# ACT converts one chunk further ahead, with a different start and a different tail, in a graph layer with LayerNorm

## The diff under test

ACT converts chunk 2hf+5 and 2hf+6 after the copy of half hf, so that six chunks (0 to 5) are turned before half 2 and the first turn of a half finds its mask made in the half before. The loads of bias and weights go from SyncE's queue to ACT's. The first chunk is loaded, converted, turned and evacuated in two pieces; half 1 is multiplied by quarters, with the projection of half 0 between them. PSUM is split into three banks for h and three for turned chunks (two and four before). In the tail VectorE looks for other values (`find_others`) before it finishes half 13, the sum of each last quarter is taken apart from its measuring, and VectorE alone finishes the last quarter. GpSimd computes the negated mean before the power. Semaphore declarations and changed lines of the general path are left out of the diff.

```diff
--- before.py
+++ after.py
@@ -31,8 +31,8 @@
     NMASK = 4
     NMT = 6
     NTOTAL = 3
-    NBANK = 2
-    NTP = 4
+    NBANK = 3
+    NTP = 3
     NY = 2
     BANK = 512
     EPS = 1e-5
...
@@ -163,10 +168,10 @@
         def convert_chunk(slot, done):
             nc.scalar.activation(mask[:, slot % NMASK], adj_sb[:, slot % NADJ], ACT.Copy, saturate=False).then_inc(done, 1)
 
-        def turn_words(slot, bank, done):
+        def turn_words(slot, bank, tiles, done):
             words = mask[:, slot].bitcast(fp32).rearrange("p (o k j) -> p o j k", o=O, j=J)
             for j in range(J):
-                for o in range(O):
+                for o in tiles:
                     place = (j * O + o) * P
                     last = nc.tensor.transpose(tp_ps[:, bank, place:place + P], words[:, o, j], identity[:, :])
             last.then_inc(done, 1)
@@ -174,6 +179,10 @@
         def evacuate(bank, place, done):
             nc.vector.tensor_copy(maskT[:, place].rearrange("k j o p e -> k (j o p e)").bitcast(u32),
                                   tp_ps[:, bank].bitcast(u32)).then_inc(done, 1)
+
+        def evacuate_tile(bank, place, o, done):
+            nc.vector.tensor_copy(maskT[:, place, :, o].rearrange("k j p e -> k j (p e)").bitcast(u32),
+                                  tp_ps[:, bank].bitcast(u32).rearrange("k (j o p) -> k j o p", j=J, o=O)[:, :, o]).then_inc(done, 1)
 
         def part_products(part, x_slot, slot, places, bank):
             n = (places.stop - places.start) * O * P
@@ -213,6 +222,12 @@
                                                scale[:, slot, s:s + 1], ALU.subtract, ALU.mult)
             last.then_inc(done, by)
 
+        def bank_of(hf, c=0):
+            return (hf + 2 if hf > 1 else 2 * hf) % NBANK if c == 0 else (bank_of(hf) + c) % NBANK
+
+        def tp_bank(u, o=0):
+            return (u + 1) % NTP if u > 0 else o
+
         block = ctx.enter_context(nc.Block())
 
         @block.sync
@@ -228,17 +243,14 @@
                     sp.wait_ge(biased, b - NX + 1)
                 load_x(sp, b, b % NX, x_loaded[b % NX])
 
-            load_unit(0)
+            for o in range(O):
+                sp.dma_start(adj_sb[:, 0, o * N:(o + 1) * N], adj_p[0, 0][:, o * N:(o + 1) * N]).then_inc(first_loaded[o], 16)
             load_batch(0)
-            load_unit(1)
-            sp.dma_start(bias_sb[:, :], bias.unsqueeze(0).to_broadcast([P, D])).then_inc(bias_loaded, 16)
-            load_unit(2)
-            sp.dma_start(w_sb[:, 0, :], weight[0]).then_inc(weights_loaded, 16)
-            for u in range(3, UNITS):
+            for u in range(1, UNITS):
                 load_unit(u)
                 if u == 3:
                     load_batch(1)
-                if u % CH == 1 and u // CH + 1 < B:
+                if u > 1 and u % CH == 1 and u // CH + 1 < B:
                     load_batch(u // CH + 1)
             for b in range(LAST):
                 sp.wait_ge(normed, CH * (b + 1))
@@ -249,7 +261,7 @@
             store(sp, LAST, LAST, HALF[0], stored)
             for c in range(2):
                 sp.wait_ge(normed, CH * LAST + 3 + c)
-                sp.wait_ge(act_normed, CH * LAST + 3 + c)
+                sp.wait_ge(act_normed, CH * LAST + 3)
                 store(sp, LAST, LAST, QUARTER[2 + c], stored)
 
             sp.wait_ge(flag_ready, 1)
@@ -299,9 +311,9 @@
                 if b >= 2:
                     pool.wait_ge(normed, CH * (b - 1))
                     pool.wait_ge(act_normed, CH * (b - 1))
-                row_scales(b % 2, tiles, scaled, by)
                 nc.gpsimd.tensor_scalar(minus_mean[:, b % 2, tiles], mean_var[:, b % 2, tiles, 0], -1.0, 0.0,
                                         ALU.mult, ALU.add).then_inc(negated, by)
+                row_scales(b % 2, tiles, scaled, by)
                 pool.wait_ge(scaled, count)
                 pool.wait_ge(negated, count)
                 nc.gpsimd.tensor_tensor(shift[:, b % 2, tiles], minus_mean[:, b % 2, tiles], scale[:, b % 2, tiles],
@@ -321,8 +333,9 @@
                     fine(b + 1)
                     bias_on(b + 1)
                 scales_half(2 * b)
-            for c in range(2):
-                scales(LAST, QUARTER[2 + c], 2 * (HALVES - 1) + c + 1, 1)
+            scales(LAST, QUARTER[2], 2 * (HALVES - 1) + 1, 1)
+            pool.wait_ge(var_ready, 2 * HALVES)
+            row_scales(LAST % 2, QUARTER[3], scaled, 1)
 
             pool.wait_ge(flag_ready, 1)
             again = pool.value_load(flag[0:1, 0:1], min_val=0, max_val=P)
@@ -340,7 +353,7 @@
         @block.scalar
         def _(act):
             def convert(u):
-                act.wait_ge(adj_loaded[u % NADJ], 16 * (u // NADJ + 1))
+                act.wait_ge(adj_loaded[u % NADJ], 16 * (u // NADJ + (1 if u % NADJ else 0)))
                 if u >= NMASK:
                     act.wait_ge(turned, u - NMASK + 1)
                 convert_chunk(u, masked)
@@ -349,14 +362,14 @@
                 act.wait_ge(multiplied, 2 * (hf + 1))
                 if hf >= 2:
                     act.wait_ge(projected, 2 * (hf - 1))
-                nc.scalar.copy(h_sb[:, hf % 2].rearrange("d t p -> d (t p)"), h_ps[:, hf % NBANK]).then_inc(h_copied, 2)
+                nc.scalar.copy(h_sb[:, hf % 2].rearrange("d t p -> d (t p)"), h_ps[:, bank_of(hf)]).then_inc(h_copied, 2)
 
             def copy_quarter(hf, c):
                 act.wait_ge(multiplied, 2 * hf + c + 1)
                 if hf >= 2:
                     act.wait_ge(projected, 2 * (hf - 1))
                 nc.scalar.copy(h_sb[:, hf % 2, QUARTER[c]].rearrange("d t p -> d (t p)"),
-                               h_ps[:, (hf + c) % NBANK, 0:O * P]).then_inc(h_copied, 1)
+                               h_ps[:, bank_of(hf, c), 0:O * P]).then_inc(h_copied, 1)
 
             def finish(b, tiles, count, by):
                 act.wait_ge(shifted, count)
@@ -368,25 +381,36 @@
             def finish_half(hf):
                 finish(hf // 2, range(HT * (hf % 2) + 1, HT * (hf % 2) + HT, O), 2 * (hf + 1), 2)
 
-            for u in range(NMASK):
-                convert(u)
-            for hf in range(HALVES - 1):
-                if hf == 0:
-                    copy_quarter(0, 0)
-                    copy_quarter(0, 1)
-                else:
-                    copy_half(hf)
-                if 2 * hf + NMASK < UNITS:
-                    convert(2 * hf + NMASK)
-                if hf >= 1:
-                    finish_half(hf - 1)
-                if 2 * hf + NMASK + 1 < UNITS:
-                    convert(2 * hf + NMASK + 1)
+            act.dma_start(bias_sb[:, :], bias.unsqueeze(0).to_broadcast([P, D])).then_inc(bias_loaded, 16)
+            act.dma_start(w_sb[:, 0, :], weight[0]).then_inc(weights_loaded, 16)
+            for o in range(O):
+                act.wait_ge(first_loaded[o], 16)
+                nc.scalar.activation(mask[:, 0, o * N:(o + 1) * N], adj_sb[:, 0, o * N:(o + 1) * N],
+                                     ACT.Copy, saturate=False).then_inc(masked if o == O - 1 else first_masked, 1)
+            convert(1)
+            convert(2)
+            copy_quarter(0, 0)
+            convert(3)
+            copy_quarter(0, 1)
+            convert(4)
+            convert(5)
+            copy_quarter(1, 0)
+            copy_quarter(1, 1)
+            convert(6)
+            convert(7)
+            finish_half(0)
+            convert(8)
+            for hf in range(2, HALVES - 1):
+                copy_half(hf)
+                if 2 * hf + 5 < UNITS:
+                    convert(2 * hf + 5)
+                finish_half(hf - 1)
+                if 2 * hf + 6 < UNITS:
+                    convert(2 * hf + 6)
             copy_quarter(HALVES - 1, 0)
             copy_quarter(HALVES - 1, 1)
             finish_half(HALVES - 2)
-            for c in range(2):
-                finish(LAST, (HT + O * c + 1,), 2 * (HALVES - 1) + c + 1, 1)
+            finish(LAST, (HT + 1,), 2 * (HALVES - 1) + 1, 1)
 
             act.wait_ge(flag_ready, 1)
             again = act.value_load(flag[0:1, 0:1], min_val=0, max_val=P)
@@ -403,14 +427,23 @@
         def _(dve):
             nc.vector.memset(seen[:, :], 0).then_inc(collected, 1)
 
+            def collect(u):
+                dve.wait_ge(collected, u + 1)
+                nc.vector.tensor_tensor(seen[:, :], seen[:, :], tp_ps[:, tp_bank(u)].bitcast(u32),
+                                        ALU.bitwise_or).then_inc(collected, 1)
+
+            def collect_first(o, done):
+                words = seen[:, :].rearrange("k (j o p) -> k j o p", j=J, o=O)[:, :, o]
+                nc.vector.tensor_tensor(words, words,
+                                        tp_ps[:, o].bitcast(u32).rearrange("k (j o p) -> k j o p", j=J, o=O)[:, :, o],
+                                        ALU.bitwise_or).then_inc(done, 1)
+
             def empty_bank(u):
                 dve.wait_ge(turned, u + 1)
                 if u >= NMT:
```

(72 more changed lines are left out.)

## What the kernel has to compute

```python
# x: (8, 1024, 128) f32; adj: (8, 1024, 1024) int32, here 0 or 1
B, N, D_IN, D_OUT, R = (8, 1024, 128, 128, 4)
rel_ids = jnp.arange(1, weight.shape[0] + 1, dtype=relation.dtype)
masks = (relation[None] == rel_ids[:, None, None, None]).astype(x.dtype)
h = jnp.einsum('rbnm,bmd->rbnd', masks, x)      # relation is adj
y = jnp.einsum('rbnd,rdo->bno', h, weight)
out = _layernorm(x + y + bias, axis=-1)
```

## Baseline

| what | before |
|---|---|
| time, median of 3 runs | 154.64 us |
| the profiled execution: its own time, its span in the profile | 155.23 us, 152.6 us |
| PE busy, share of the span | 123.6 us, 81% |
| DVE / ACT / POOL busy | 85.2 / 83.2 / 68.3 us |
| from 45.45 to 53.70 us (one half): PE, DVE, ACT, POOL busy | 7.52, 5.01, 5.08, 3.24 us |
| DMA rate, 29.0 to 53.7 us; 53.7 to 119.7 us | 417 to 421 GB/s; 299 GB/s |
| PE idle until ACT's mask was there | 17.2 us in 14 waits, the longest 7.7 us |
| granted clock of TensorE, mean of the span | 0.984 |

### Its profile

The page is one execution under the profiler, slowest core; times in us unless marked ns, Lnnn a source line. Parts: engine busy times, 40 slices in busy tenths (PEclk is TensorE's granted clock), DMA queues, the critical chain, the costliest instruction groups (busy, mean ns, idle before and its releaser), DMA issues.

```text
span 152.6 us, 2160 instructions
## 1 busy us (share of the span) xinstructions
PE 123.6 (81%) x690; PEld 73.8 (48%) x690; DVE 85.2 (56%) x265; ACT 83.2 (55%) x83; POOL 68.3 (45%) x80
## 2 busy tenths in 40 slices
PE   0079759989898989898998989898989899898800
PEld 0056637455463636363745546363636373567600
DVE  1170363838565656657393846565655739385851
ACT  3553754482828385665748282838466674812311
POOL 1005393070857159342937095715844393203341
PEclk9999999999999999999999999999999999999985
DMA  5969999999999999999897949499921000301221
GB/s 152 427 249 424 426 409 429 419 416 420 427 418 411 419 416 431 415 419 415 296 353 282 350 129 357 137 309 313 415 85 77 0 0 4 137 0 41 99 103 41
DMA packets 7500, 42.22 MB, mean 277 GB/s; under 512 B 832, under 2 KB 1344, under 8 KB 3392
## 3 DMA queue, kind: packets, MB, share of 16 engines
q1 hardware_dynamic: 7488, 42.08, 70.3%
HBM read 37.88 MB, written 4.19 MB: 276 GB/s over the span
## 4 chain that ended last, share of the span: by engine, by line
ACT 33%; issue 27%; PE 27%; DVE 6%; DMA 3%; POOL 1%; DVEq 0%; POOLq 0%; ACTq 0%
ACT mask L164 32%; PE h_ps L183 17%; PE tp_ps L171 9%; DMA adj_sb<-in_adj_dram 3%; DVE maskT L175 2%; PE y_ps L190 1%; DVE stats L196 1%; DVE total L421 1%; POOL scale L208 1%; DVE mean_var L201 1%; ACT h_sb L352 1%; DVE above L462 0%; DVE out_sb L212 0%; DVE seen L412 0%; DVE var_eps L205 0%
## 5 line engine op out<-in xcount | busy, mean ns | idle before, releaser
L164 ACT ACTIVATE mask<-adj_sb 128x2048 fp8e4<-128x2048 int32 x32 | 61.0, 1905 | 10.2 <-DMA adj_sb<-in_adj_dram 10.2
L208 POOL TENSOR_TENSOR scale<-var_eps,power 128x4 f32<-128x4 f32 (+1 forms) x17 | 16.6, 976 | 63.3 <-issue 31.9
L175 DVE COPY maskT<-tp_ps 128x512 uint32<-128x512 uint32 x32 | 22.0, 686 | 31.4 <-PE tp_ps L171 31.4
L171 PE MATMUL tp_ps<-identity,mask 128*128 128x128 f32 x128 | 22.1, 297 | 17.2 <-ACT mask L164 17.2
L183 PE MATMUL h_ps<-maskT,x_sb 128*128 128x512 fp8e4 (+1 forms) x144 | 32.6, 369 | 3.2 <-DVE maskT L175 3.2
L183 PE MATMUL h_ps<-maskT,x_rest 128*128 128x512 fp8e4 (+1 forms) x144 | 32.6, 370 | 0.0
L183 PE MATMUL h_ps<-maskT,x_fine 128*128 128x512 fp8e4 (+1 forms) x144 | 32.6, 369 | 0.0
L352 ACT COPY h_sb<-h_ps 128x512 f32<-128x512 f32 x14 | 8.2, 587 | 39.9 <-issue 35.7
L171 PEld LDWEIGHTS tp_ps<-identity,mask 128*128 128x128 f32 x128 | 18.0, 206 | 24.0 <-ACT mask L164 16.1
L160 POOL TENSOR_TENSOR x_bias<-x_sb,bias_sb 128x1024 f32<-128x1024 f32 x8 | 19.0, 2372 | 9.9 <-DVE x_fine L157 9.9
L183 PEld LDWEIGHTS h_ps<-maskT,x_sb 128*128 128x128 bf16 x144 | 13.9, 98 | 19.1 <-DVE maskT L175 2.2
(11 more groups left out here) (22 smaller groups left out, 24.1 us busy)
## 6 DMA issues: line engine op xcount, KB each, us to landing
adj_sb<-in_adj_dram SPq DMA_DIRECT2D x32, 1024.0 KB, 12.7
x_sb<-in_x_dram SPq DMA_DIRECT2D x8, 512.0 KB, 14.5
out_dram<-out_sb SPq DMA_DIRECT2D x7, 512.0 KB, 7.0
out_dram<-out_sb SPq DMA_DIRECT2D x1, 256.0 KB, 2.0
out_dram<-out_sb SPq DMA_DIRECT2D x2, 128.0 KB, 1.9
bias_sb<-in_L_gnn_bias_dram SPq DMA_DIRECT2D x1, 64.0 KB, 9.0
w_sb<-in_L_gnn_weight_dram SPq DMA_DIRECT2D x1, 64.0 KB, 10.7
```

The costliest lines, as they stand in the source:

```text
L164: nc.scalar.activation(mask[:, slot % NMASK], adj_sb[:, slot % NADJ], ACT.Copy, saturate=False).then_inc(done, 1)
L171: last = nc.tensor.transpose(tp_ps[:, bank, place:place + P], words[:, o, j], identity[:, :])
L175: nc.vector.tensor_copy(maskT[:, place].rearrange("k j o p e -> k (j o p e)").bitcast(u32), tp_ps[:, bank].bitcast(u32)).then_inc(done, 1)
L208: nc.gpsimd.tensor_tensor(scale[:, slot, tiles], var_eps[:, slot, tiles], power[:, tiles], ALU.pow).then_inc(done, by)
```

## Measured

New time over old: 0.933, so faster.

The changed kernel takes 144.28 us (median of 4 runs, 143.59 to 144.51) against 154.52 us before (154.24 to 154.83, 4 runs): ratio 0.933, 95% interval 0.929 to 0.937. The forecast was 137.2 us, range 134.8 to 141.5. The changed kernel is faster, but by 7.1 us less than forecast. The profiled execution took 144.26 us; its span is 142.4 us (152.6 before).

The account below looks back on a forecast made before the run. The prediction took TensorE as nearly the bound in the steady part, held up by waits for ACT. From 154.6 us it subtracted 13 (steady halves), 2.4 (start) and 2 (tail), giving 137.2 us, range 134.8 to 141.5.

Parts of the forecast that it names:

- The period of a half: Steady part: TensorE waits 1.03 us per half for ACT; converting one chunk further ahead saves 13 x 1.0 = 13 us.
- The thirteenth half: Half 2, the first of the thirteen halves (2 to 14) forecast to gain 1.0 us each.
- The 2 us in the tail: After the last projection: VectorE's sum follows at once, 1.8 us, plus a little from two tiles finished on VectorE.
- The step that failed: Start: chunk 5, there at 22.78, converted, turned and evacuated, allows half 2 from about 26 instead of 28.71.
- the 2.4 us forecast for it: Gain forecast at the start from the earlier half 2, after some expected loss to rearranged queues.
- The second step that failed: Start: bias and weights on another queue change little by themselves, as the same bytes have to land.
- the 17.4 forecast: Whole kernel: total forecast gain in us, made of 13 steady part, 2.4 start and 2 tail.
- The way to end slower: Loads: small packets or new order leave every chunk 4.5 us apart, DMA bounds all, near 165 us; chance slower 0.02.

## Review

### Why the prediction was right about the steady part and the tail, and wrong about the start

The change made the kernel faster, 144.28 us for 154.52, because ACT's conversion no longer stands between TensorE and its next turn: twelve halves take 7.25 us each instead of 8.25. The forecast was 137.2 us. The difference lies wholly in the start, before half 3: in the trace it took 40.73 us, where it took 36.97 before the change and was to take 33.6.

- **The period of a half was right.** The forecast had TensorE's work back to back, 7.23 us, against a period of 8.26: 1.0 us to gain in each half. Twelve halves came down from 98.96 to 86.96 us, 7.25 each. ACT, VectorE and the loads did not hold them above 7.3. With the earlier conversion alone in the old kernel the twelve took the same 86.96 us, so none of the other parts is needed for it; the time was then 142.12 us, ratio 0.915, where the whole change had 0.933. Of the 1.0 us the trace before shows 0.73 as idle time of TensorE; the rest stood in its busy time, 7.52 us in a half. The thirteenth half, half 2, was counted too and did not come down: 8.26 us before, 8.85 after.
- **The 2 us in the tail were right in size.** From the start of half 15 to the end 16.67 us became 14.71. The step was to see that VectorE's last sum began 1.85 us after the last projection had ended, and would not have to. That sum now starts 9.23 us after the start of half 15 instead of 10.70, which is 1.5 us (1.8 were forecast), and from it to the end it is 5.48 us instead of 5.97, which is 0.5 (0.2 were forecast). With the earlier conversion alone, and so the old tail, the stretch took 16.6 us; the parts of the new tail were not tried one by one.
- **The step that failed: half 2 can begin as soon as chunk 5, the last that it needs with the new order, has landed and been converted, turned and evacuated, at about 26 us.** With the 2.4 us forecast for it, half 2 was to begin at 26.3 and half 3 at about 33.6; they began at 31.88 and 40.73. The last chunk's arrival was taken as the bound, and TensorE's own program between was not counted. Half 1 multiplied by quarters (one chunk at a time) did begin sooner, 4.15 us behind the second quarter of half 0 instead of 5.44. But from its start to that of half 2 it took 10.10 us instead of 7.24: turns 4 and 5 come after the products instead of between them, so nothing covers their evacuation, which left TensorE idle for 2.1 us, and the turn of chunk 3, 0.5 us, now lies in this stretch too. Chunk 5, converted at 25.0, was turned only by 29.8 and evacuated at 31.8. With half 1 multiplied whole again, the time fell from 144.28 to 141.09 us; in the traces 3.2 us of the start went with it, half of them order and half the clock of the next point. This is the larger of the two parts of the miss (the other, late x, is 2.5 us in the traces) and the main cause that the change gave 10.2 us and not 17.4.
- **A part of that was the clock, which the prediction did not consider.** About a microsecond after the idle time of 2.1 us ended, the granted clock fell to 0.50 (the lower of its two levels, 1.2 of 2.4 GHz), and half 2 took 8.85 us. With 1.8 us of useless matmuls in this gap the clock stayed at 1.00 and the span fell by 1.8 us (time 142.26). That the half-rate level follows idle time agrees with the Trainium skill, "TensorE: Matmul & The Clock Gate", section "What's actually happening", by which a clock gate follows how busy the engine has been.
- **The second step that failed: that bias and weights on another queue change little, as the same bytes have to land.** The bytes are the same, and by 11.4 us DMA had moved 3.1 MB with these two loads in either place, but their place in the order is not. Issued at 0.80 and 1.22 us, ahead of x, they (64 KB each, in rows of 512 bytes) held the rate of the first 7.8 us to 195 GB/s, and x was there at 9.42 instead of 6.88 us. The first products wait for x and for VectorE's work on it. With these two loads back in their old places, x was there at 6.89 and the time fell from 144.28 to 141.30 us. The Trainium skill says in "DMA: Bandwidth & Descriptors", section "Issuing engines are not separate DMA queues", that transfers started by different engines run on the same 16 DMA engines and interleave. The run agrees: another issuing engine gave no lane of its own, only an earlier place.
- **The two together explain 5.2 of the 7.1 us.** With both undone the time was 139.09 us, inside the forecast range; steady part and tail were unchanged. In the traces it is 5.8 us (span 136.6 for 142.4), and 0.8 of that is the slow pace of the first matmuls, which ends sooner in some runs than in others. The 1.4 us by which this trace still misses the forecast (136.6 us against 152.6 less the 17.4 forecast, 135.2) are the failed step once more: half 2 began at 27.67, not at 26.3, since half 1's third pass of 1.8 us still lies behind the turn of chunk 5, and the forecast let half 2 start as soon as that chunk was evacuated. By the times 1.9 us are left and not 1.4: the profiled execution took 2.5 us more than its span here and 1.9 in the changed kernel; why is not shown.
- The first chunk in two pieces was not tried by itself. With bias and weights in their old places, and so x there when it was before (6.89 us), the first products began at 8.84 us instead of 9.56; these 0.7 us are the most that it can be given. The PSUM banks, three and three, and GpSimd's new order were not tried by themselves either.

The way to end slower that was named with the forecast, chunks landing every 4.5 us throughout, did not come: in the changed kernel DMA ran at 406 to 436 GB/s in every fortieth of the span from 7 to 82 us.

### What to carry to other kernels

Where one engine's steady period is longer than the sum of its pieces back to back, and the wait is for work that could be done a step earlier, the difference is what the change is worth, times the steps; here 1.0 us was forecast and 1.00 measured. A start or an end has to be summed on the bounding engine instruction by instruction, in its program order: "the last input is there at t" is only a lower bound. And a small load moved to an idle queue does not become free: ask what it now stands in front of. Here two of 64 KB, issued ahead of the first large loads, brought x 2.5 us later.

### What the runs showed of the hardware

In the midst of otherwise dense work, one gap of 2.1 us before half 2 was followed by a granted clock of 0.50, in the changed kernel and in the one with bias and weights put back, and cost 1.6 us each time. A gap of 1.59 us before half 1, in the kernel before, was followed by no fall. Moreover, the first matmuls of every kernel ran slowly (eight matmuls of 256 columns in 1.89 us, later in 1.08), though the record of the granted clock reads 1.00 there. In this stretch the record does not tell the pace; the durations do. How long it lasts differs: the first quarter took 5.0 us in the changed kernel and 4.1 us in the one with half 1 whole, with nothing changed in its code.

VectorE and GpSimd got in each other's way at the start of the changed kernel. In its timeline, once x is there:

```profile
9.54 3.32 POOL L165 TENSOR_TENSOR x_bias<-x_sb,bias_sb 128x1024 f32<-128x1024 f32 x1 [8.13 <-DMA x_sb<-in_x_dram]
...
11.22 2.71 DVE L162 TENSOR_TENSOR x_fine<-x_rest 128x1024 bf16<-128x1024 f32 x1
```

VectorE's subtraction took 2.71 us and ended 1.07 us after GpSimd's addition; GpSimd's took 3.32 us and ended 2.2 us after VectorE's earlier one (9.42 to 10.65). With bias landing later they did not overlap, and took 1.21 and 2.36. What each took after the other had ended, 1.07 and 2.2 us, is about what it takes alone: the times look as if they ran one after the other, not both at once. This agrees with the Trainium skill, "SBUF — State Buffer", section "SBUF: two separate sides", by which the two share a pair of ports as an exclusive lock. Here it cost nothing: TensorE's third pass, which reads `x_fine`, started at 14.76 behind its second pass without a wait.
